# A graph network's node ranking and same-source tables: counting sort over degree buckets, and comparison squares cut to what a tile can hold

### What is the reference?

```python
edge_index = jnp.stack([src, dst])
x = _layernorm(x + L0(x, edge_index, edge_weight, ...))  # segment_sum(x[col] * w, row), then a two-layer net
x = _layernorm(x + L1(x, src, dst, ...))                 # rsqrt of out/in degrees, segment_sum(h[src], dst)
x = _layernorm(x + L2(x, src, dst, ...))                 # sum, squares, max, min over the edges of a node
x = _layernorm(x + L3(x, src, dst, edge_weight, ...))    # segment_sum(w * x[src], dst) @ W + b
```

### What was edited?

The rank now comes from a counting sort. Degrees are capped at 47; a one-hot over 48 buckets and 25 tiles is multiplied on TensorE with a triangle of ones and with all ones, a scan over bucket and tile gives each node's place, and 25 products of one-hots move number, first edge and degree into rank order on chip. The comparison of all keys, the key's trip through DRAM, the 25 scatters and the read back are gone. Zero writes in the first stage go from 20 to 10; the other 40 are in the second stage, each issued when the one before has landed. In rank order the degrees rise, so tile t can hold at most `KT[t]` edges per node: 18, 18, 18, 20, 20, 22, 24, ... up to 38 for the fourteenth and 40 from the fifteenth on; the comparison runs over KT[t] x KT[t].

```diff
-KEY = 4096
-KEYCAP = 2047
+BUCKETS = 48
+BN = BUCKETS * NT
+KT = [min(K, 2 * -(-(E // (NP - P * t - (P - 1))) // 2)) for t in range(NT)]
 CH = 32
 NCH = EC // CH
-DT0 = 13
...
-        key = tsb("key", [P, NT])
-        neg_key = tsb("neg_key", [P, NT])
-        key_t = tsb("key_t", [NT, P])
-        key_row = tsb("key_row", [P, NP])
-        junk = big_a[:, 0:NP].bitcast(BF16).rearrange("p (two n) -> p two n", two=2)
+        before_b, ones_b = tsb("before_b", [P, P], BF16), tsb("ones_b", [P, P], BF16)
+        iota_bucket, iota_q = tsb("iota_bucket", [P, BUCKETS]), tsb("iota_q", [P, P])
+        capped = tsb("capped", [P, NT])
+        in_bucket = tsb("in_bucket", [P, BUCKETS, NT], BF16)
+        place_of_all = tsb("place_of_all", [P, BN])
         rank = tsb("rank", [P, NT])
-        rank_i = tsb("rank_i", [P, NT], I32)
-        ranked = tsb("ranked", [P, NT, 4], I32)
+        rank_i = tsb("rank_i", [P, 3, NT], I32)
+        rank_lo, rank_hi = tsb("rank_lo", [P, NT]), tsb("rank_hi", [P, NT])
+        at_lo = big_a[:, 0:NP].rearrange("p (t q) -> p t q", t=NT)
+        at_hi = big_a[:, NP:NP + NT * NT].rearrange("p (t u) -> p t u", t=NT)
+        moved = big_a[:, NP + NT * NT:NP + 4 * NT * NT].rearrange("p (t f u) -> p t f u", t=NT, f=3)
...
-        ZERO_A, ZERO_B = 8, 20
+        ZERO_B = ZG
...
-                for t in range(ZERO_A):
-                    sp.dma_start(rows[t], zeros[:, :]).then_inc(zero_out[t // ZG], 16)
-                sp.wait_ge(keyt_ready, 1)
-                sp.dma_start(keys_dram.rearrange("o (t p) -> (o t) p", p=P), key_t[:, :]).then_inc(key_out, 16)
-                sp.wait_ge(key_out, 16)
-                sp.dma_start(key_row[:, :], keys_dram.to_broadcast([P, NP])).then_inc(key_in, 16)
-                for t in range(ZERO_A, ZERO_B):
+                for t in range(ZERO_B):
                     sp.dma_start(rows[t], zeros[:, :]).then_inc(zero_out[t // ZG], 16)
...
-                in_turn = [t for both in zip(range(DT0), range(DT0, 2 * DT0)) for t in both if t < NT]
-                for n, t in enumerate(in_turn):
-
-                    pool.wait_ge(ranked_ready, n + 1)
-                    scatter(ranked_dram, rank_i[:, t:t + 1], ranked[:, t, :]).then_inc(ranked_out, 16)
-                pool.wait_ge(ranked_out, 16 * NT)
-                pool.dma_start(node_of_rank[:, :, :], ranked_dram.rearrange("(t p) f -> p t f", p=P)).then_inc(ranked_in, 16)
-                pool.wait_ge(ranked_in, 16)
-
             @block.tensor
             def _(pe):
-                hist, prefix, totals, keyt = banks[:, 0, 0:NT], banks[:, 1, 0:NT], banks[:, 2, 0:NT], banks[0:NT, 3, 0:P]
+                hist, prefix, totals = banks[:, 0, 0:NT], banks[:, 6, 0:NT], banks[:, 6, 32:32 + NT]
                 count_ends(pe, hist, 0)
                 pe.wait_ge(const_step, CONSTS)
                 pe.wait_ge(deg_ready, 1)
                 nc.tensor.matmul(prefix, before[:, :], deg[:, :], start=True, stop=True)
                 nc.tensor.matmul(totals, ones[:, :], deg[:, :], start=True, stop=True).then_inc(pre_done, 1)
-                pe.wait_ge(key_ready, 1)
-                nc.tensor.transpose(keyt, key[:, :], ident[:, :]).then_inc(keyt_done, 1)
-
-            @block.scalar
-            def _(act):
-
-                act.wait_ge(key_in, 16)
-                act.wait_ge(neg_ready, 1)
-                for t in range(DT0, NT):
-                    nc.scalar.activation(junk[:, 1, :], key_row[:, :], ACT.Sign, bias=neg_key[:, t:t + 1],
-                                         accum_out=rank[:, t:t + 1]).then_inc(act_rank, 1)
-                    act.wait_ge(act_rank, t - DT0 + 1)
+                pe.wait_ge(bucket_ready, 1)
+                for to, weights in ((0, before_b), (3 * 512, ones_b)):
+                    for a in range(0, BN, 512):
+                        b = min(a + 512, BN)
+                        last = nc.tensor.matmul(flat[:, to + a:to + b], weights[:, :],
+                                                in_bucket[:, :, :].rearrange("p b t -> p (b t)")[:, a:b], start=True, stop=True)
+                last.then_inc(bucket_psum, 1)
+                pe.wait_ge(place_ready, 1)
+                for t in range(NT):
+                    last = nc.tensor.matmul(banks[:, 7, 0:3 * NT], at_lo[:, t, :], moved[:, t, :, :].rearrange("p f u -> p (f u)"),
+                                            start=t == 0, stop=t == NT - 1)
+                last.then_inc(moved_psum, 1)
 
             @block.vector
             def _(dve):
@@ -392,42 +386,62 @@
                 nc.vector.tensor_copy(deg[:, :], banks[:, 0, 0:NT]).then_inc(deg_ready, 1)
                 dve.wait_ge(deg_ready, 1)
                 dve.wait_ge(const_step, CONSTS)
-                s(nc.vector.tensor_scalar(key[:, :], deg[:, :], float(KEYCAP), float(KEY), ALU.min, ALU.mult))
-                s.settle()
-                nc.vector.tensor_tensor(key[:, :], key[:, :], node_id[:, :], ALU.add).then_inc(key_ready, 1)
-                dve.wait_ge(key_ready, 1)
-                nc.vector.tensor_scalar(neg_key[:, :], key[:, :], -1.0, -0.5, ALU.mult, ALU.add).then_inc(neg_ready, 1)
-                dve.wait_ge(keyt_done, 1)
-                nc.vector.tensor_copy(key_t[:, :], banks[0:NT, 3, 0:P]).then_inc(keyt_ready, 1)
+                s(nc.vector.tensor_scalar(capped[:, :], deg[:, :], float(BUCKETS - 1), None, ALU.min))
+                s.settle()
+                wide = [P, BUCKETS, NT]
+                nc.vector.tensor_tensor(in_bucket[:, :, :], capped[:, None, :].to_broadcast(wide),
+                                        iota_bucket[:, :, None].to_broadcast(wide), ALU.is_equal).then_inc(bucket_ready, 1)
 
                 dve.wait_ge(pre_done, 1)
-                s(nc.vector.tensor_copy(total[:, :], banks[:, 2, 0:NT]))
+                s(nc.vector.tensor_copy(total[:, :], banks[:, 6, 32:32 + NT]))
                 s.settle()
                 dve.wait_ge(zero_set, 1)
                 s(nc.vector.tensor_tensor_scan(running[:, :], total[:, :], zeros[:, 0:NT], 0.0, ALU.add, ALU.add))
                 s.settle()
                 s(nc.vector.tensor_tensor(running[:, :], running[:, :], total[:, :], ALU.subtract))
                 s.settle()
-                s(nc.vector.tensor_tensor(first[:, :], running[:, :], banks[:, 1, 0:NT], ALU.add))
-                s.settle()
-                s(nc.vector.tensor_copy(ranked[:, :, 0], node_id[:, :]))
-                s(nc.vector.tensor_copy(ranked[:, :, 1], first[:, :]))
-                s(nc.vector.tensor_copy(ranked[:, :, 2], deg[:, :]))
-                s(nc.vector.memset(ranked[:, :, 3], 0))
-                dve.wait_ge(key_in, 16)
-                for t in range(DT0):
-                    s(nc.vector.tensor_scalar(junk[:, 0, :], key_row[:, :], key[:, t:t + 1], 0.0, ALU.is_gt, ALU.add,
-                                              accum_out=rank[:, t:t + 1]))
-                    s.settle()
-                    nc.vector.tensor_scalar(rank_i[:, t:t + 1], rank[:, t:t + 1], -1.0, float(NP - 1), ALU.mult, ALU.add
-                                            ).then_inc(ranked_ready, 1)
-                    if DT0 + t < NT:
-                        dve.wait_ge(act_rank, t + 1)
-                        nc.vector.tensor_scalar(rank_i[:, DT0 + t:DT0 + t + 1], rank[:, DT0 + t:DT0 + t + 1],
-                                                -0.5, float(NP // 2 - 1), ALU.mult, ALU.add).then_inc(ranked_ready, 1)
-
-                dve.wait_ge(ranked_in, 16)
-                s(nc.vector.tensor_copy(deg_rank[:, :], node_of_rank[:, :, 2]))
+                s(nc.vector.tensor_tensor(first[:, :], running[:, :], banks[:, 6, 0:NT], ALU.add))
+
+                dve.wait_ge(bucket_ready, 1)
+                dve.wait_ge(bucket_psum, 1)
+                in_all = flat[:, 3 * 512:3 * 512 + BN]
+                s(nc.vector.tensor_tensor_scan(place_of_all[:, :], in_all, zeros[:, 0:BN], 0.0, ALU.add, ALU.add))
+                s.settle()
+                s(nc.vector.tensor_tensor(place_of_all[:, :], place_of_all[:, :], in_all, ALU.subtract))
+                s.settle()
+                s(nc.vector.tensor_tensor(place_of_all[:, :], place_of_all[:, :], flat[:, 0:BN], ALU.add))
+                s.settle()
+                s(nc.vector.tensor_tensor(place_of_all[:, :], place_of_all[:, :],
+                                          in_bucket[:, :, :].rearrange("p b t -> p (b t)"), ALU.mult))
+                s.settle()
+                s(nc.vector.tensor_reduce(rank[:, :], place_of_all[:, :].rearrange("p (b t) -> p t b", t=NT), AX.X, ALU.add))
+                s.settle()
+                s(nc.vector.tensor_copy(rank_i[:, 0, :], rank[:, :]))
+                s.settle()
+                s(nc.vector.tensor_scalar(rank_i[:, 1, :], rank_i[:, 0, :], P.bit_length() - 1, None, ALU.arith_shift_right))
+                s(nc.vector.tensor_scalar(rank_i[:, 2, :], rank_i[:, 0, :], P - 1, None, ALU.bitwise_and))
+                s.settle()
```

(68 more changed lines are left out.)

### What did one profiled run look like?

The page is one execution under the profiler, slowest core; times in us unless marked ns, Lnnn a source line. Parts: engine busy times, 40 slices in busy tenths (PEclk is TensorE's granted clock), DMA queues, the critical chain, the costliest instruction groups (busy, mean ns, idle before and its releaser), DMA issues. The chain is left out here.

```text
span 2549.6 us, 40630 instructions
## 1 busy us (share of the span) xinstructions
PE 1777.6 (70%) x9108; PEld 1323.5 (52%) x9108; DVE 1521.3 (60%) x2617; ACT 537.0 (21%) x894; POOL 1358.9 (53%) x1508
## 2 busy tenths in 40 slices
PE   4000000699995537857998389999999999949985
PEld 4000000466664326634555277887888888725653
DVE  7767888777774332211222288888888778613462
ACT  0500000122221101210111143444444444400000
POOL 5363778776667740040110176456666656627675
PEclk9999999999997778869999689999999999969988
DMA  4978630477763312059998233223222223249984
GB/s 199 376 268 315 242 120 1 125 217 217 218 205 104 104 52 83 31 169 324 318 318 283 68 106 93 70 77 87 85 84 84 85 79 91 93 142 343 340 262 134
DMA packets 290222, 421.18 MB, mean 165 GB/s; under 512 B 34954, under 2 KB 257623, under 8 KB 283364
## 3 DMA queue, kind: packets, MB, share of 16 engines
q1 hardware_dynamic: 232820, 313.23, 37.1%
q0 software_dynamic: 53632, 103.38, 13.8%
q10 hardware_dynamic: 3696, 3.67, 0.4%
HBM read 323.24 MB, written 97.01 MB: 165 GB/s over the span
## 5 line engine op out<-in xcount | busy, mean ns | idle before, releaser
L198 POOL DMA_INDIRECT big_a<-p_dram,pna_stage x480 | 456.0, 950 | 281.7 <-DVE banks L1467 150.7
L201 POOL DMA_INDIRECT dense<-dense_stage x456 | 473.5, 1038 | 178.7 <-issue 152.3
L618 PE MATMUL banks<-turned_w,xg 128*128 128x320 f32 x1000 | 300.8, 445 | 141.0 <-DVEq L797 121.2
L606 PE MATMUL banks<-ident,wt 128*128 128x128 f32 x625 | 97.8, 295 | 303.4 <-DMA wt<-dense 302.5
L618 PEld LDWEIGHTS banks<-turned_w,xg 128*128 128x128 f32 x1000 | 183.9, 196 | 220.9 <-issue 167.4
L809 DVE TENSOR_TENSOR big_b<-big_b,banks 128x640 f32<-128x640 f32 x250 | 205.4, 821 | 102.3 <-PE banks L618 63.7
L606 PEld LDWEIGHTS banks<-ident,wt 128*128 128x128 f32 x625 | 93.6, 206 | 322.7 <-issue 308.5
L1509 ACT ACTIVATE m<-z 128x512 f32 x238 | 148.0, 630 | 330.0 <-PE banks L1566 269.6
L1650 PE MATMUL banks<-wt,big_b 128*128 128x320 f32 x600 | 183.3, 456 | 39.5 <-DMA wt<-dense 37.8
L1545 PE MATMUL banks<-wpost,aggt 128*128 128x512 f32 x400 | 205.3, 595 | 0.0
L639 ACT ACTIVATE turned_w<-banks 128x640 f32<-128x640 f32 x125 | 86.1, 704 | 537.9 <-PE banks L606 536.3
(11 more groups left out here) (285 smaller groups left out, 2799.3 us busy)
## 6 DMA issues: line engine op xcount, KB each, us to landing
wt<-dense SPq DMA_DIRECT2D x325, 640.0 KB, 9.9
dense<-zeros SPq DMA_DIRECT2D x50, 1600.0 KB, 5.9
big_a<-p_dram,pna_stage POOLq DMA_INDIRECT x480
dense<-dense_stage POOLq DMA_INDIRECT x456
big_b<-in_xT SPq DMA_DIRECT2D x1, 3200.0 KB, 13.7
big_c<-in_x SPq DMA_DIRECT2D x1, 3200.0 KB, 15.4
x_dram<-x1g SPq DMA_DIRECT2D x5, 640.0 KB, 3.2
big_b<-x_dram ACTq DMA_DIRECT2D x5, 640.0 KB, 4.5
```

Of the source, the lines that this page charges most:

```text
L198: return nc.gpsimd.indirect_dma_start(to, None, table, IndirectOffsetOnAxis(ap=index, axis=0))
L201: return nc.gpsimd.indirect_dma_start(table, IndirectOffsetOnAxis(ap=index, axis=0), rows, None, **how)
L606: last = nc.tensor.transpose(flat[:, (q % 2) * 1024 + i * P:(q % 2) * 1024 + (i + 1) * P], wt[:, q, i, :, 0], ident[:, :])
L618: last = nc.tensor.matmul(banks[:, 4 + 2 * h + half, 0:HGT], xg[:, h * P:(h + 1) * P], turned_w[:, q, half * HGT:(half + 1) * HGT], start= ...
```

### How long did it take before?

| | us |
|---|---|
| median of three runs | 2551.85 (2546.88 to 2559.0) |
| the profiled execution | 2551.26 |
| its span | 2549.6 |
| PE / DVE / ACT / POOL busy | 1777.6 / 1521.3 / 537.0 / 1358.9 |

### Faster or slower?

Change in run time: -3.8%.

| | before | after |
|---|---|---|
| median of four runs on this chip, us | 2555.43 | 2462.12 |
| ratio after to before, 95% interval | | 0.9624 (0.9593 to 0.9655) |
| span of the profiled execution, us | 2549.6 | 2462.4 |
| second stage begins (TensorE's first instruction in it), us | 138.0 | 87.6 |
| first / last scatter into `dense`, us | 248.8 / 927.7 | 155.6 / 840.9 |

The account below looks back on a forecast made before the run. The prediction took GpSimd's chain of scatters into dense to bound the first 954 us: its end 77 us earlier, plus perhaps 5 us from shorter DVE passes, later stages unchanged, so 2552 less 82 gives 2470 us, range 2445 to 2498.

Parts of the forecast that it names:

- Who sets the end: First 954 us: GpSimd's scatters into dense, 248.8 to 927.7 us, set the end; moving their start and rate moves it.
- The earlier second stage: End of the first stage: the second stage begins near 100 us, 38 us earlier than 138.2 us.
- The new ranking itself: First stage, from the degrees (about 68 us): the new path to rank order takes some 32 us.
- The wait for tables: Second stage: seven tiles' tables cost about 38 us, under the gathers; first scatter near 173 us, 76 us earlier.
- The gathers: Start of the second stage: GpSimd issues its 50 gathers in some 73 us, as before.
- The chain's rate: Scatters beside tables, loop and tail: 138, 270 and 162 operations, ending near 851 us, 77 us earlier.
- the bonus: Beside the tables: shorter DVE passes hold up GpSimd less, worth perhaps 5 us more.
- The rival: Second stage: 40 serial zero writes land in 11 us or more, time stays 2555 us; chance within 0.5%: 0.03.

### Why was the prediction right?

The time went to 2462 us, 93 us under the kernel before on the same chip, where 82 us less had been forecast with a time of 2470 us. **The main cause is that GpSimd's chain of 456 scatters starts 93.2 us earlier**, at 155.6 us in place of 248.8; its length hardly changed (678.9 us before, 685.3 after), and all behind it took the same 1622 us. Of the 93.2 us, 50.4 come from the second stage's earlier start (87.6 us, not 138.0) and 42.8 from the wait for tables that is gone inside it. When the first scatter of the changed kernel alone was held back by 52 us, 43 us of that reached the last scatter and 42 the time.

**Who sets the end.** The prediction said that the chain of scatters does, not TensorE's loop. Right: with a ScalarE table load taken out of the loop's body the loop ran 1.2 us a tile faster over 250 us, and the kernel kept its time (0.9633 of before against 0.9632).

**The earlier second stage.** It was to begin 38 us earlier and did so by 50.4 us. The new ranking itself was sized right, 32 us. The step that was mis-sized is its beginning: the degrees were put at about 68 us, with no row beside it. The event of the kernel before that stands near there is the issue for the key's broadcast, at 71 us. That issue stood behind a wait of 14.3 us for the key's write to DRAM; the degrees were there at 54.8 us. The round trip through DRAM thus counted among what was kept, though the change removes it.

**The wait for tables.** The first group of scatters waits for seven tiles' tables. Their wait was to vanish under the 50 gathers that GpSimd issues first, and it did, but with little to spare: the seven tables took 45 us from their first pass, not 38, and were ready at 150.5 us; the gathers ended at 153.4, and the first scatter followed at 155.6. The gathers took 65 us, not the 73 read from before. This goes with the squares: 72.3 and 73.8 us in the two traces with 40x40, 64.4 to 65.0 in the six with cut squares, since VectorE's passes hold up gathers as they do scatters (below). So the first scatter came 17 us before its forecast of 173 us: 12 from the stage's start, 8 from the gathers, less 3 around them. With the cut squares alone the first scatter came 42 us earlier, and the kernel took 2519.82 us against 2565.72; with the sort alone the first scatter came 50 us earlier, and the kernel took 2521.67 us.

**The chain's rate.** The chain was forecast at 678 us from the rates of the kernel before, and 5 us less because shorter passes on VectorE hold GpSimd up less. It took 685.3. The 678 is itself mis-added: at those rates (148 operations in 201.2 us beside the tables, 288 in 330 us beside the loop, 136 in 148 us at the tail) 182 us of tables take 134 operations, not 138, and the 320 us up to 675 take 279, not 270; the last scatter, without the bonus, would then have been put at 846 us, not 851. The bonus did come: VectorE's passes held GpSimd's scatters, and the copies that fill the block they read (staging copies), up for 36.1 us in place of 46.3. Yet an operation beside the tables took 1.40 us (before, 1.35), and behind them 1.14 (before, 1.13). Two things outweighed the bonus, for which the sum had no term: the staging copies waited 21.8 us for the landing of earlier scatters in place of 12.4, and a scatter that nothing holds up took 0.97 us in place of 0.96, some 5 us over the chain. Their causes stay open. So the two errors, 17 us on the start and 12 us on the length with its bonus, went against each other, and that the sum came out closer than its terms is luck.

**The rival.** The time was to stay if the 40 serial zero writes landed in 11 us or more each. They took 6.3 us. The part of the change that moved ten of them out of the first stage was needed, though: with 20 writes left there, the second stage began at 120.1 us in place of 87.6, and the kernel took 37 us more. The sort is worth its 50 us of earlier start only because the writes that would then have ended the stage were moved as well. With ten writes left there SyncE's wait for them ended 5.7 us before the stage did, so little of this margin remains.

**Why GpSimd is slower beside the tables.** Of VectorE's five long passes over a tile's square three have two inputs in SBUF (1.88 us each at 40x40) and two are sums with one input (1.82 us). In the kernel before, GpSimd's scatters beside them (start, duration):

```profile
375.25 1.89 DVE L763 SCALAR_TENSOR_TENSOR seen<-big_c,ones,earlier 128x1600 f32<-128x1600 f32 x1
375.42 2.56 POOL L201 DMA_INDIRECT dense<-dense_stage  x1 [0.17 <-POOL dense_stage L509]
377.05 1.88 DVE L765 SCALAR_TENSOR_TENSOR big_c<-big_c,ones,tab_edge 128x1600 f32<-128x1600 f32 x1
378.29 1.47 POOL L201 DMA_INDIRECT dense<-dense_stage  x1 [0.30 <-issue]
378.96 1.82 DVE L769 TENSOR_REDUCE count<-seen 128x40 f32<-128x1600 f32 x1
380.06 0.96 POOL L201 DMA_INDIRECT dense<-dense_stage  x1 [0.30 <-DMA dense<-dense_stage]
```

The first two scatters end 0.84 and 0.83 us after the end of the two-input pass that ran when they began; the third, beside a sum, takes 0.96 us. In the whole trace 45 scatters began during such a pass and took 1.72 us in the mean, 42 of them ending about 0.84 us after the pass; the other three, which began within 0.1 us of its start, were not held up. The 42 scatters that began during a sum took 0.96 us in the mean, like all the rest. The other seven traces show the same, each with at most four that were not held up. The Trainium skill (GPSIMD Engine Reference, Specifications) says that GpSimd shares its SBUF interfaces with VectorE and contends with VectorE instructions that have two SBUF inputs; these rows agree, and the sums of nearly the same length are the comparison.

The zero writes are not needed for it: in the kernel before, 99 operations between 335 and 468 us, with a DMA share of 0.10, took 133.0/99 = 1.34 us each, and 64 operations beside the writes, at a share of 0.68, took 1.35 (GpSimd busy and its `dense_stage` operations, clock, DMA share, GB/s):

```profile
248.80:335.00 86.20, 67.41 (x64) 1.00 0.68 242
335.00:468.00 133.00, 109.51 (x99) 1.00 0.10 29
```

### What carries over to other kernels?

Find the one engine whose serial chain spans the stage, and ask of each part of a change when it lets that chain start: here both halves paid almost only through the first scatter, 44 and 46 us, and almost added up. After shortening what ends a stage, look for the next that ends it, such as transfers that were free behind it. And date a result by the instruction that makes it, not by a transfer that follows it behind a wait.

### What was not expected of the hardware?

Removing the Sign passes of the old ranking put an activation table load into the aggregation loop, 25 times 1283 ns, where a load before the loop had served before. With it a turn of the loop took 17.1 us, TensorE waited 30.8 us for ScalarE between 380 and 660 us (12.6 with the Copy below), and its granted clock in the loop was 0.93 to 0.97 instead of 1.00; one small Copy ahead of the loop left a single load, and the turn took 15.9 us at a clock of 0.98. The Trainium skill (ScalarE: Activation LUTs, What ACT_TABLE_LOAD costs) gives the same 1283 ns for the load, and the trace agrees. Here it cost no time that the runs could tell (0.9633 against 0.9632), since the loop waits for GpSimd in the end anyway; where a loop is the limit, an estimate of 1.2 us a turn (17.1 less 15.9), and up to 2 us against the 15.2 us of a turn in the kernel before, would count.

A scatter or a gather that GpSimd began during a VectorE pass with two inputs in SBUF did not go on beside it but ended about 0.84 us after it, as much as 2.57 us in place of 0.97. So long passes on VectorE can lengthen a chain on GpSimd even where it does not wait for their results: a scatter or staging copy took 1.34 to 1.44 us with its idle time beside the comparison passes, and 1.13 to 1.16 us beside the loop's passes of 0.82 us, which have one input in PSUM.
